# One load of TensorE's address registers for two batches, in the second pass of a graph layer

## The chip, the cores and the metric

The kernel runs on one core of a Trainium2 chip. The metric is the device time of one launch in microseconds. The engines of a core are named as in the profile: PE (TensorE's matmuls), PEld (its weight loads), DVE (VectorE), ACT (ScalarE), POOL (GpSimd) and SP (SyncE, which issues most transfers). A name with a "q" behind it is the engine's sequencer, which reads instructions, does register arithmetic, waits for semaphores and hands the work on.

## The reference

Four graph layers run one after the other on 3125 nodes of 128 features and 100000 edges (src, dst). Each is added to x, and the rows are normalised. The first layer, cut to what matters:

```python
ef = concatenate([x[src], x[dst], edge_attr_2], axis=-1)
h = ef @ W1 + b1
h = (h - mean(h, axis=0)) * rsqrt(var(h, axis=0) + 1e-5) * gamma + beta
msgs = relu(h) @ W2 + b2
sums = segment_sum(msgs, src, num_segments=n_nodes)
x = layernorm(2 * x + sums / (out_degree + 1))
```

The edited stage computes the sums by src of relu(h). W2 is applied afterwards, to the sums of the nodes and not to the edges.

## The kernel before, in words

**Tiles.** The edges lie sorted by src in tiles of 128, and the tiles are filled up to 806. The nodes are cut into 25 windows of 128. Each tile belongs to one window, a table in DRAM and then SBUF says which: `tab0`, three rows of 62 x 16 integers on partitions 0 to 2. A batch has B = 13 tiles and takes BP = 16 places of a row, so three places of each batch hold nothing. Row 1 holds the column of PSUM at which a tile's window begins.

**Layer 0** has two passes. The first (`stage_edge_mlp`, from line 1302) makes h of every edge, adds up the squares for the variance, and stores h (in DRAM `c`, a batch to 832 KB). The second (`stage_edge_sum`, the edited one, from line 1519) loads it again and adds it up by node.

**The second pass.** 62 batches run in 31 loop bodies of two, the first body peeled off. Even batches use the first half of each double buffer, odd ones the second.
- SP (line 1537) loads `c` of batch b into `c_in` as soon as the messages of batch b - 2 are made.
- VectorE makes the one-hot matrices of a batch's first nine tiles (line 1546: columns against the local node numbers), once batch b - 2 is summed; then the messages (line 1554), a maximum of c_in and a row of floors, once c_in is there.
- ScalarE makes the one-hots of the last four tiles: distances (line 1574) ahead, then one activation (line 1578) after batch b - 2 is summed. Behind its last batch it makes `pair_locs` (line 1584) for layer 1 and then copies its share of the sums out of PSUM (line 1587); VectorE copies the other share (line 1559).
- GpSimd only issues gathers for `pair_tiles` at the stage's start (line 1564).
- TensorE multiplies each tile's messages by its one-hot matrix into the accumulator in PSUM at the tile's window (line 1601). The program has one matmul for a tile; the profile shows two weight loads and two matmuls for each, as the operands are f32. The start column of the window comes from a register.

`some_offsets` (line 1261) reads n integers of a row into n registers of the engine's sequencer (line 1265). GROUPS (line 1218) cuts a batch into tiles 0 to 4, 4 to 7, 7 to 10 and 10 to 13, with a load of registers ahead of each group. `need` (line 1226) is a wait of the engine for a semaphore, `batches` (line 1234) and `peeled` (line 246) make the loop. The waits for one-hots and messages of a batch stand behind its first load of registers. All instructions of an engine pass its sequencer in the order in which they are written.

**Elsewhere.** Layer 1 (`stage_gcn`, line 1777) loads 8 registers a group by the same function, layer 2 (lines 2099, 2109 and 2110) 7 or 14, layer 3 (lines 2291 and 2292) 4 or 3. At the kernel's start GpSimd makes the counting rows and zeroes two tiles (lines 591 to 598), for which SP's load of x waits (line 569).

```python
GROUPS = [(0, 4), (4, 7), (7, 10), (10, 13)]
```

Of the kernel before, what the change touches and what calls it, by code (L numbers as in the profile page):

```python
# [19 lines left out]
ds = bass.ds  # L20

N, F, E, R = 3125, 128, 100000, 8
P = 128
NW = -(-N // P)
# [3 lines left out]
B = 13  # L28
BP = 16
# [200 lines left out]
def passed(S, **added):  # L230

    for name, k in added.items():
        S[name].n += k
# [29 lines left out]
def over_w(ap, w):  # L263

    return ap.unsqueeze(1).to_broadcast([P, w, F])
# [257 lines left out]
def stage_setup(nc, S, top, front, d, K):  # L523
# [15 lines left out]
    with Memory(nc) as m:  # L539
# [48 lines left out]
        @block.gpsimd  # L588
        def _(pool):
            step = Chain(pool, S["pool_steps"])  # L590
            nc.gpsimd.iota(K["col"][:, :], [[1, NKEY]], base=0, channel_multiplier=0,
                           allow_small_or_imprecise_dtypes=True).then_inc(S["iota_made"].sem, 1)
            nc.gpsimd.iota(K["row"][:, :], [[1, 1]], base=0, channel_multiplier=1,
                           allow_small_or_imprecise_dtypes=True).then_inc(S["iota_made"].sem, 1)
            nc.gpsimd.iota(K["tile_no"][:, :], [[1, BODY]], base=0, channel_multiplier=BODY,
                           allow_small_or_imprecise_dtypes=True).then_inc(S["iota_made"].sem, 1)
            nc.gpsimd.memset(K["X"][:, NW - 1:NWP, :], 0.0).then_inc(zeroed.sem, 1)
            nc.gpsimd.memset(K["w1c_wide32"][:, :, :], 0.0).then_inc(zeroed.sem, 1)

            step(nc.gpsimd.memset(pad[:, :, :], 0.0))  # L600
            step(nc.gpsimd.memset(pad[:, 0, 0:1], -1.0))
            nc.gpsimd.memset(pad[:, 1, 1:2], -1.0).then_inc(S["pad_made"].sem, 1)
            step.end()
# [614 lines left out]
GROUPS = [(0, 4), (4, 7), (7, 10), (10, 13)]  # L1218
# [7 lines left out]
def need(eng, signal, count, base=0):  # L1226

    if isinstance(count, int) and count <= 0 and not (isinstance(base, int) and base + count > 0):
        return  # L1230
    eng.wait_ge(signal.sem, signal.n + base + count)

def batches(eng, n_bodies, batch):

    def body(i, first):
        for h in range(2):
            batch(2 * i + h, h, i)
    peeled(eng, n_bodies, body)
# [21 lines left out]
def some_offsets(eng, row, at, n, top):  # L1261

    Memory.made += 1
    regs = [eng.alloc_register(name=f"some_{Memory.made}_{u}") for u in range(n)]
    eng.load(regs, row[:, ds(at, n)])
    return [eng.snap(r, donate=True, min_val=0, max_val=top) for r in regs]
# [7 lines left out]
def clear_acc(nc, K, psum):  # L1274

    for c in range(0, ACC, 512):
        last = nc.tensor.matmul(psum[:, c:c + 512], K["zeros"][:, 0:P], K["zeros"][:, :], start=True, stop=True)
    return last
# [240 lines left out]
def stage_edge_sum(nc, S, top, d, K):  # L1519

    with Memory(nc) as m:
        c = m.sb("c_in", [P, 2, B, F])
        msg = m.sb("messages", [P, 2, B, F])
        oh = m.sb("onehot", [P, 2, B, P])
        far = m.sb("distance", [P, 2, B - BY_VECTOR, P])
        tiles = m.sb("pair_tiles", [P, PC, P, REC0])
        acc = m.ps("acc", [P, 4096])
        block = m.block()
        c_in = (S["c_in0"], S["c_in1"])  # L1530
        bodies = T0 // BODY

        @block.sync
        def _(sp):
            def batch(b, h, i):
                need(sp, S["messages_made"], b - 1)
                sp.dma_start(c[:, h, :, :].rearrange("p t f -> p (t f)"),
                             d["c"][ds(b, 1), :, :].rearrange("o p f -> (o p) f")).then_inc(c_in[h].sem, 16)
            batches(sp, bodies, batch)

        @block.vector
        def _(v):
            def onehot(b, h):
                shape = [P, BY_VECTOR, P]
                need(v, S["summed"], b - 1)
                nc.vector.tensor_tensor(oh[:, h, 0:BY_VECTOR, :], K["col"][:, 0:P].unsqueeze(1).to_broadcast(shape),
                                        K["loc0"][:, ds(b * B, BY_VECTOR)].unsqueeze(2).to_broadcast(shape),
                                        ALU.is_equal).then_inc(S["onehot_made"].sem, 1)

            def batch(b, h, i):  # L1550

                onehot(b, h)
                need(v, c_in[h], 16 * (i + 1))
                nc.vector.tensor_tensor(msg[:, h, :, :], c[:, h, :, :], over_w(K["floor"][:, :], B), ALU.max)\
                    .then_inc(S["messages_made"].sem, 1)
            batches(v, bodies, batch)
            nc.vector.memset(K["ST"][:, ACC:], 0.0)
            v.wait_ge(S["summed"].sem, S["summed"].n + 2 * bodies)
            nc.vector.tensor_scalar(K["ST"][:, 0:HALF_OUT], acc[:, 0:HALF_OUT], K["one"][:, 0:1], None, ALU.mult)

        @block.gpsimd
        def _(pool):
            for j in range(PC):
                nc.gpsimd.indirect_dma_start(tiles[:, j, :, :].rearrange("p e c -> p (e c)"), None,
                                             d["rec0"][0:TILES * P, :].rearrange("(t e) c -> t (e c)", e=P),
                                             bass.IndirectOffsetOnAxis(ap=K["pair_tile"][:, j:j + 1], axis=0))\
                    .then_inc(S["tiles_in"].sem, 16)

        @block.scalar
        def _(act):  # L1570
            def batch(b, h, i):

                for u in range(BY_VECTOR, B):
                    nc.scalar.activation(far[:, h, u - BY_VECTOR, :], K["col"][:, 0:P], ACT.Abs, scale=-1.0,
                                         bias=K["loc0"][:, ds(b * B + u, 1)]).then_inc(S["distance_made"].sem, 1)
                need(act, S["distance_made"], (B - BY_VECTOR) * (b + 1))
                need(act, S["summed"], b - 1)
                nc.scalar.activation(oh[:, h, BY_VECTOR:B, :], far[:, h, :, :], ACT.Relu, scale=-1.0, bias=K["ones"][:, 0:1])\
                    .then_inc(S["rest_made"].sem, 1)
            batches(act, bodies, batch)  # L1580
            act.wait_ge(S["tiles_in"].sem, 16 * PC)
            for k in range(2):
                for j in range(PC):
                    nc.scalar.activation(K["pair_locs"][:, k, j, :], tiles[:, j, :, k], ACT.Identity,
                                         bias=K["pair_base"][:, k, j:j + 1])
            act.wait_ge(S["summed"].sem, S["summed"].n + 2 * bodies)
            nc.scalar.activation(K["ST"][:, HALF_OUT:ACC], acc[:, HALF_OUT:ACC], ACT.Copy, scale=K["one"][:, 0:1])

        @block.tensor
        def _(pe):  # L1590
            clear_acc(nc, K, acc)

            def batch(b, h, i):
                for g, (s, e) in enumerate(GROUPS):
                    win = some_offsets(pe, K["tab0"][1:2, :], b * BP + s, e - s, (NW - 1) * P)
                    if g == 0:
                        need(pe, S["onehot_made"], b + 1)
                        need(pe, S["rest_made"], b + 1)
                        need(pe, S["messages_made"], b + 1)
                    for u in range(s, e):  # L1600
                        last = nc.tensor.matmul(acc[:, ds(win[u - s], P)], msg[:, h, u, :], oh[:, h, u, :], start=False,  # L1601
                                                stop=True, skip_group_check=True)
                last.then_inc(S["summed"].sem, 1)
            batches(pe, bodies, batch)
    n = 2 * bodies
    passed(S, messages_made=n, summed=n, onehot_made=n)
# [926 lines left out]
```

## Time and profile before

| | us |
|---|---|
| median of 3 runs | 7672.66 |
| lowest and highest | 7670.03, 7673.53 |
| the profiled execution's own time | 7681.53 |
| its span in the profile | 7679.8 |

The profile holds one execution, and its span is 1.7 us shorter than that execution's time. Its page gives busy times by engine; questions to the trace give the records of a line or a tile, the order of time in a stretch, and busy times by stretch. All stretches are in us from the span's start. Each stage is a block, and the engines meet at its end before the next begins.

### The profile page before, as it was taken

The numbers are of one execution on the slowest core, as the hardware profiler recorded it, in microseconds if no ns is written. First come the engines' busy times: TensorE is split into PE (matmuls) and PEld (weight loads), VectorE is DVE, ScalarE is ACT, GpSimd is POOL, SyncE is SP. The second block draws the span as 40 slices with busy tenths as digits, with TensorE's granted clock in tenths as the row PEclk, the third lists the DMA queues.
The fourth block names the chain that finished last, engine by engine and source line by source line (L and its number), as shares of the span: only waits on it lengthen the run. The fifth ranks groups of instructions, "written<-read, shape, count | busy, mean of one in ns | idle before, by whom it ended". The sixth has DMA issues, their size and how long they took to land. (4 is left out here: it accounts for less than half of the span.)

```text
span 7679.8 us, 95643 instructions
## 1 busy us (share of the span) xinstructions
PE 4121.9 (54%) x24285; PEld 3515.2 (46%) x24286; DVE 3702.3 (48%) x8367; ACT 1044.4 (14%) x2174; POOL 4621.7 (60%) x4811
## 2 busy tenths in 40 slices
PE   1045835565667688577777832334433334555554
PEld 0023625555555577467666632333333332445453
DVE  8999786666655577734444322222222222233233
ACT  1000002222223433211111100000000001111111
POOL 4777767777720100067777477776677773776771
PEclk6555556666689799766666766666666665777777
DMA  2000003333354100122222322222222221222220
GB/s 69 10 2 2 2 4 103 104 106 107 107 149 156 36 0 0 43 81 52 52 52 52 101 52 52 52 52 63 92 52 52 52 52 43 57 58 53 57 58 25
DMA packets 422876, 443.80 MB, mean 58 GB/s; under 512 B 313978, under 2 KB 330450, under 8 KB 422542
## 3 DMA queue, kind: packets, MB, share of 16 engines
q0 software_dynamic: 152688, 264.85, 13.7%
q1 hardware_dynamic: 261154, 124.92, 6.0%
q10 hardware_dynamic: 8928, 52.83, 1.8%
q8 instruction: 40, 0.66, 0.0%
q14 instruction: 66, 0.54, 0.0%
HBM read 340.09 MB, written 108.53 MB: 58 GB/s over the span
## 5 line engine op out<-in xcount | busy, mean ns | idle before, releaser
L1997 POOL DMA_INDIRECT Y_rows<-scratch_Y,rel_rows x2352 | 2261.8, 962 | 1488.6 <-DMA scratch_Y<-Y_window 772.4
L2114 PE MATMUL acc<-Y_rows,onehot 128*128 x5040 | 980.0, 382 | 1438.7 <-SPq L1947 1352.5
L2114 PEld LDWEIGHTS acc<-Y_rows,onehot 128*128 128x128 f32 x5040 | 945.8, 293 | 1466.8 <-issue 1466.7
L2046 DVE TENSOR_SCALAR onehot<-col,loc,edge_weight 128x128 f32<-128x128 f32 x2520 | 667.2, 367 | 1532.0 <-PE acc L2114 1516.7
L2225 POOL DMA_INDIRECT T_rows<-scratch_T,dir_rows x784 | 755.7, 964 | 340.4 <-issue 246.0
L1343 POOL DMA_INDIRECT Q_rows<-scratch_Q,rows x806 | 764.3, 948 | 267.5 <-issue 222.9
L915 POOL DMA_INDIRECT scratch_rec<-scatter_recs,scatter_rows x782 | 773.3, 989 | 250.3 <-issue 231.4
L1495 PE MATMUL psum_h<-PN,onehotT 128*128 x1612 | 519.1, 463 | 410.4 <-ACT attr_termsT L1450 212.8
L1495 PEld LDWEIGHTS psum_h<-PN,onehotT 128*128 128x128 f32 x1612 | 421.1, 320 | 474.0 <-issue 437.6
L2317 PE MATMUL acc<-w1e_wide,attrT 112*128 112x128 f32 x1568 | 300.7, 348 | 372.8 <-DVE messages L2247 342.8
L2317 PEld LDWEIGHTS acc<-w1e_wide,attrT 112*128 112x128 f32 x1568 | 265.4, 253 | 399.0 <-DVE messages L2247 354.7
L2247 DVE TENSOR_TENSOR messages<-acc,T_rows 128x512 f32<-128x512 f32 x224 | 140.0, 625 | 634.3 <-DMA T_rows<-scratch_T,dir_rows 322.8
L1786 PE MATMUL acc<-H,blocks 128*128 x2816 | 393.0, 283 | 0.0
L2102 PE MATMUL acc<-inv_count,onehotT 128*128 x1680 | 304.2, 317 | 140.6 <-ACT onehotT L1971 140.6
L2102 PEld LDWEIGHTS acc<-inv_count,onehotT 128*128 128x128 f32 x1680 | 293.5, 270 | 164.9 <-issue 164.9
L2298 PE MATMUL acc<-messages,onehot 128*128 x1680 | 300.6, 332 | 88.0 <-issue 87.8
L1786 PEld LDWEIGHTS acc<-H,blocks 128*128 128x128 f32 x2816 | 344.3, 193 | 0.0
L2298 PEld LDWEIGHTS acc<-messages,onehot 128*128 128x128 f32 x1680 | 263.3, 237 | 119.7 <-issue 117.2
L1177 PE MATMUL count_psum<-onehot_key,onehot_local 100*128 100x225 bf16 x1000 | 206.6, 392 | 185.3 <-DVE onehot_key L1054 185.3
L1360 DVE TENSOR_TENSOR c<-psum_h,Q_rows 128x512 f32<-128x512 f32 x248 | 140.8, 589 | 332.3 <-PE psum_h L1498 197.4
L2032 DVE TENSOR_TENSOR onehot_relation<-col,edge_types 128x112 f32<-128x112 f32 x60 | 16.5, 275 | 583.1 <-ACT inv_rows L1974 583.1
L1601 PE MATMUL acc<-onehot,messages 128*128 128x128 f32 x1612 | 245.4, 292 | 92.1 <-issue 88.7
(462 smaller groups left out, 6571.1 us busy)
## 6 DMA issues: line engine op xcount, KB each, us to landing
scratch_c<-c_gamma ACTq DMA_DIRECT2D x62, 832.0 KB
c_in<-scratch_c SPq DMA_DIRECT2D x62, 832.0 KB, 4.5
scratch_Y<-Y_window SPq DMA_DIRECT2D x75, 512.0 KB, 2.6
Y_rows<-scratch_Y,rel_rows POOLq DMA_INDIRECT x2352
slots<-scratch_rec SPq DMA_DIRECT2D x806, 2.0 KB
Q_rows<-scratch_Q,rows POOLq DMA_INDIRECT x806
T_rows<-scratch_T,dir_rows POOLq DMA_INDIRECT x784
scratch_rec<-scatter_recs,scatter_rows POOLq DMA_INDIRECT x782
```

What stands on the lines that cost most here:

```text
L915: nc.gpsimd.indirect_dma_start(d["rec0"][:, :], bass.IndirectOffsetOnAxis(ap=idx_ring[0:parts, h, k:k + 1], axis=0), rec_ring[0:parts, h, ...
L1343: nc.gpsimd.indirect_dma_start(q[:, h, u, :], None, d["Q"][:, :], bass.IndirectOffsetOnAxis(ap=idx[:, h, u:u + 1], axis=0))\
L1495: nc.tensor.matmul(o, ohT[:, g % 2, (u - s) * P:(u - s + 1) * P], K["PNf"][:, ds(win[u], F)], start=True, stop=False)
L1601: last = nc.tensor.matmul(acc[:, ds(win[u - s], P)], msg[:, h, u, :], oh[:, h, u, :], start=False, stop=True, skip_group_check=True)
L1786: last = nc.tensor.matmul(acc[:, ds(dst[u], P)], blocks[:, g % 2, u * P:(u + 1) * P], H[:, ds(src[u], F)], start=False, stop=True, skip_gr ...
L1997: nc.gpsimd.indirect_dma_start(rows[:, to, :], None, table, bass.IndirectOffsetOnAxis(ap=K["rel_rows"][:, t:t + 1], axis=0))\
L2046: made = nc.vector.tensor_scalar(oh[:, h, u, :], K["col"][:, 0:P], loc[:, t], K["weight"][:, t], ALU.is_equal, ALU.mult)
L2102: made = nc.tensor.matmul(ps_r[:, (u - s) * R:(u - s + 1) * R], ohT[:, (u - s) * P:(u - s + 1) * P], K["inv_count"][:, ds(win_r[u - s], R) ...
L2114: added = nc.tensor.matmul(ps[:, ds(win[u], P)], oh[:, h, u, :], rows_f[:, ds(at[u], F)], start=False, stop=True, skip_group_check=True)
L2225: nc.gpsimd.indirect_dma_start(rows[:, b % 2, u, :], None, table, bass.IndirectOffsetOnAxis(ap=K["dir_rows"][:, t:t + 1], axis=0))\
L2298: last = nc.tensor.matmul(acc[:, ds(win[u - s], P)], oh[:, h, u, :], msg_f[:, ds(at[u - s], F)], start=False, stop=True, skip_group_check= ...
L2317: last = nc.tensor.matmul(bank[:, (u - s) * F:(u - s + 1) * F], attrT[0:w, h, int(k), :], K["w1e_wide"][0:w, half, u - PARTS_T[k][0], :], ...
```

## The change

The loop body of two batches loads the registers of both at once, 32 places of row 1 of `tab0` from a place that is a multiple of 32, of which 26 hold a tile's column. The load stands ahead of the even batch; the odd batch uses registers 16 to 28 of the same load. The waits for one-hots and messages stay ahead of each batch's matmuls. As the empty places are now read too, GpSimd zeroes `tab0` at the kernel's start. The order of the matmuls is the same. Layer 1's code stays at 8 registers a group.

```diff
@@ stage_setup, GpSimd
             nc.gpsimd.iota(K["tile_no"][:, :], [[1, BODY]], base=0, channel_multiplier=BODY,
                            allow_small_or_imprecise_dtypes=True).then_inc(S["iota_made"].sem, 1)
+            nc.gpsimd.memset(K["tab0"][:, :], 0)
             nc.gpsimd.memset(K["X"][:, NW - 1:NWP, :], 0.0).then_inc(zeroed.sem, 1)
@@ stage_edge_sum, TensorE
+            wins = None
+
             def batch(b, h, i):
-                for g, (s, e) in enumerate(GROUPS):
-                    win = some_offsets(pe, K["tab0"][1:2, :], b * BP + s, e - s, (NW - 1) * P)
-                    if g == 0:
-                        need(pe, S["onehot_made"], b + 1)
-                        need(pe, S["rest_made"], b + 1)
-                        need(pe, S["messages_made"], b + 1)
-                    for u in range(s, e):
-                        last = nc.tensor.matmul(acc[:, ds(win[u - s], P)], msg[:, h, u, :], oh[:, h, u, :], start=False,
-                                                stop=True, skip_group_check=True)
+                nonlocal wins
+                if h == 0:
+                    wins = some_offsets(pe, K["tab0"][1:2, :], i * (2 * BP), 2 * BP, (NW - 1) * P)
+                win = wins[h * BP:h * BP + B]
+                need(pe, S["onehot_made"], b + 1)
+                need(pe, S["rest_made"], b + 1)
+                need(pe, S["messages_made"], b + 1)
+                for u in range(B):
+                    last = nc.tensor.matmul(acc[:, ds(win[u], P)], msg[:, h, u, :], oh[:, h, u, :], start=False,
+                                            stop=True, skip_group_check=True)
                 last.then_inc(S["summed"].sem, 1)
```

## Rows read from the trace of the kernel before

**Rows 1.** The page's first line.
```profile
span 7679.8 us, 95643 instructions
```

**Rows 2.** Stretch: us, busy of PE, PEld, DVE, ACT, POOL, clock, DMA, GB/s.
```profile
2300.00:2400.00 100.00, 72.77 (x481) 59.24 (x482) 58.22 (x38) 35.41 (x94) 0.00 (x0) 1.00 0.48 161
```

**Rows 3.** Records of line 1601: count, ns min/median/max, first and last start.
```profile
L1601 PE MATMUL acc<-onehot,messages x1612: 274/275/576, 2194.3 to 2528.1; 128*128 128x128 f32 x180
...
  issue: 226.6, 485
```

**Rows 4.** Timeline, 2380 to 2390: start, us, what, idle before and releaser.
```profile
2381.52 0.93 PE L1601 MATMUL acc<-onehot,messages 128*128 128x128 f32 x6 [0.36 <-issue]
...
2382.59 1.36 DVE L1546 TENSOR_TENSOR onehot<-col,loc 128x1152 f32<-128x1152 f32 x1 [2.40 <-PE acc L1601]
...
2382.71 1.15 PE L1601 MATMUL acc<-onehot,messages 128*128 128x128 f32 x8 [0.26 <-issue]
...
2383.87 1.89 DVE L1554 TENSOR_TENSOR messages<-c_in,floor 128x1664 f32<-128x1664 f32 x1
...
2388.31 1.15 PE L1601 MATMUL acc<-onehot,messages 128*128 128x128 f32 x8 [0.60 <-issue]
```

**Rows 5.** Records of line 1265, 2380.5 to 2382.3: the loads of three and of four registers.
```profile
L1265 PEldq TENSOR_LOAD <-tab x2: 339/556/774, 2380.6 to 2381.9; - x2
```

**Rows 6.** Records of tile c_in, 2240 to 2510.
```profile
L1537 SPq DMA_DIRECT2D c_in<-scratch_c x49: 332/337/338, 2245.2 to 2505.0; - x49
...
DMA to landing us min/median/max: 4.2/4.4/4.7
```

**Rows 7.** Lines 1265 and 2114: 8 (pairs), 14 and 7 registers; issue in layer 2.
```profile
L1265 PEldq TENSOR_LOAD <-pairs x352: 587/592/600, 2618.5 to 3150.4; - x176
...
L1265 PEldq TENSOR_LOAD <-tab x2: 1334/1338/1342, 4516.9 to 4518.4; - x2
...
L1265 PEldq TENSOR_LOAD <-tab x2: 1339/1530/1722, 3612.6 to 3615.4; - x2
...
L2114 PEldq FUSED_REGOPS  x14: 55/55/60, 4514.3 to 4516.3; - x14
...
L2114 PE MATMUL acc<-Y_rows,onehot x12: 421/421/576, 4514.4 to 4516.9; 128*128 x12
```

**Rows 8.** Timeline at the stage's start.
```profile
2192.13 1.89 DVE L1554 TENSOR_TENSOR messages<-c_in,floor 128x1664 f32<-128x1664 f32 x1 [3.12 <-DMA c_in<-scratch_c]
...
2194.25 6.76 PEld L1601 LDWEIGHTS acc<-onehot,messages 128*128 128x128 f32 x40 [4.36 <-issue]
...
2195.21 1.88 DVE L1554 TENSOR_TENSOR messages<-c_in,floor 128x1664 f32<-128x1664 f32 x1
```

**Rows 9.** Lines 254, 1265 and 1601: TensorE's sequencer, 2386 to 2389.
```profile
L254 PEldq ALU_OP  x1: 32/32/32, 2387.0 to 2387.0; - x1
...
L1265 PEldq TENSOR_LOAD <-tab x1: 342/342/342, 2387.5 to 2387.5; - x1
...
L1601 PEldq FUSED_REGOPS  x4: 37/37/37, 2388.2 to 2388.6; - x4
```

**Rows 10.** Records of tile c_in, 2207 to 2208: batch 5's load.
```profile
L1537 SPq DMA_DIRECT2D c_in<-scratch_c x1: 333/333/333, 2207.2 to 2207.2; - x1
...
DMA to landing us min/median/max: 6.3/6.3/6.3
```

**Rows 11.** Timeline at the stage's end.
```profile
2517.68 0.72 ACT L1578 ACTIVATE onehot<-distance,ones 128x512 f32<-128x512 f32 x1 [3.43 <-PE acc L1601]
...
2518.31 9.22 ACT L1584 ACTIVATE pair_locs<-pair_tiles,pair_base 128x128 f32<-128x128 f32 x22
...
2528.42 1.82 DVE L1559 TENSOR_SCALAR ST<-acc,one 128x1536 f32<-128x1536 f32 x1 [7.38 <-PE acc L1601]
```

**Rows 12.** Timeline at the kernel's start.
```profile
1.68 0.83 POOL L598 MEMSET w1c_wide<- 84x896 f32 x1
...
3.56 0.42 SPq L568 DMA_DIRECT2D ea<-in_edge_attr  x1
```

## The prediction

> **What bounds the kernel now.** I read the page first: the profiled execution spans 7679.8 us [rows 1]. Each stage is a block of its own with its own limit, so I went to the edited one, layer 0's second pass. The stretch view shows it at full TensorE clock (1.00, the 2.4 GHz level) with TensorE's matmuls busy 72.77 of 100 us, VectorE 58.22, ScalarE 35.41 and the DMA engines 48% [rows 2]. Nothing is full, yet the pace is fixed. The records of line 1601 say why: 1612 matmuls, two for each of 806 tiles, from 2194.3 to 2528.1 us, and an engine idle for 226.6 us with "issue" as the cause, 485 times [rows 3]. In order of time [rows 4], the matmuls pause 0.26 to 0.60 us after each group of 3 or 4 tiles, and no other engine is named as the releaser.
>
> In that pause TensorE's sequencer is reading SBUF into its address registers. One load of three registers takes 0.774 us, one of four 0.339 us [rows 5]. A batch of 13 tiles has groups of 4, 3, 3, 3, so 0.34 + 3 x 0.77 = 2.7 us of loads. The sequencer has two jobs, these loads and the issue of tiles, and no load overlaps the issue of a tile. The sequencer is the bound, and VectorE waits for it (2.40 us before the one-hot at 2382.59, released by "PE acc") [rows 4]. A pair of batches takes (2505.0 - 2245.2) / 24 = 10.82 us, from the first and last of 49 issues of c_in [rows 6].
>
> **The price of the new load.** The eight loads of a pair (4, 3, 3, 3 twice) disappear, and one of 32 registers takes their place; the register operation ahead of each goes with it. No load of 32 stands in the trace. The nearest are: 8 registers 0.592, 14 registers 1.338, and 7 registers whose place is not a multiple of four 1.722 us [rows 7]. Lower end: a load that costs no more than that of 14, 1.34 us; an execution below that has no row to stand on. I take 2.11 because the load of 14 has the same aligned form.
>
> The Trainium skill (Runtime: NRT & Kernel Launch, section Instruction fetch mechanics) says that register loads cost about 200 ns per register even in bulk. It would give 6.4 us for 32 registers, and 10.7 us for a pair; this trace disagrees with it for aligned fours (0.339 us for four, 0.592 us for eight), and agrees roughly where registers are read singly.
>
> **The new pair of batches, step by step.** Zero is the first weight load of the even batch.
> - TensorE: 8 matmuls took 1.15 us and 6 took 0.93 [rows 4], so 0.11 each; 26 take 0.93 + 20 x 0.11 = 3.16 us. The sum signal reaches VectorE 0.15 us later (matmuls end at 2381.52 + 0.93 = 2382.45, the one-hot starts at 2382.59) [rows 4]: 3.3.
> - VectorE then makes the next even batch's one-hot, and 1.28 us after its start the messages start; they take 1.89 [rows 4]: 6.5. The odd batch's one-hot and messages follow at once; at the stage's start two messages with a one-hot between, none waiting, start 3.08 us apart (2192.13, 2195.21) [rows 8]. So the odd messages start at 4.6 + 3.08 = 7.7 and end at 9.56.
> - TensorE's sequencer sees them 0.14 later (messages end 2194.02, first weight load 2194.25, less 0.09 from a tile's register operation to its weight load) [rows 8], issues 13 tiles at 0.12 (four register operations from 2388.2 to 2388.6), and through the loop's branch reaches the next load 0.6 after the last one (loop's ALU operation 2387.0, one tile later than the last; load 2387.5) [rows 9]: 9.70 + 1.44 + 0.6 = 11.75.
> - The new load ends at 13.86; checks and waits of the even batch take 0.44 more (load at 2387.5 of 0.342, first matmul 2388.31) [rows 4, 9]: 14.3.
>
> This chain crosses two pairs, so a pair takes 14.3 / 2 = **7.15 us**. The sequencer alone would need 2.11 + 0.44 + 1.5 + 0.3 + 1.44 + 0.6 = 6.4; VectorE 2 x 3.08 = 6.2; TensorE 5.8. None of them is the bound alone: the wait for the odd batch's messages now ends last in the sequencer, and behind that wait stand 13 tiles, the branch and the load, on which the next even batch waits. The sequencer can run ahead of the matmuls: in layer 2 it had issued 14 tiles (28 matmuls) and gone on to its load while 12 matmuls had started [rows 7].
>
> The transfer is nearly late too. c_in is issued when the messages have freed its buffer, lands in 4.4 us (4.2 to 4.7) [rows 6], and the next messages take 1.89; with hand-overs of 0.2 (as 0.15 above) a buffer needs 6.5 to 6.8 us against 7.15. It stays hidden with about half a microsecond to spare, at an engine share of 0.48 x 10.82 / 7.15 = 0.73. ScalarE, 35.41 us busy of 100 now [rows 2], stays under 54%.
>
> **The ends.** The first five batches are bound by landings of 6.3 us and more beside the gathers of pair_tiles, which the edit does not move. Batch 5's buffer lands at 2207.2 + 6.3 = 2213.5 [rows 10], and its messages end near 2215.6. 28 pairs later batch 61's messages are made at 2215.6 + 28 x 7.15 = 2415.8; its matmuls start about 0.5 later, behind batch 60's, and end 3.16 after that, 2419.5. The tail changes cover: ScalarE's pair_locs work starts when batch 59 is summed and ends 9.85 later (2517.68 to 2527.53) [rows 11], hidden now by 10.8 us of matmuls, but only by 7.15 then. So ScalarE's copy of its share of the sums starts at 2419.5 - 7.15 + 9.9 = 2422.2 and, as long as VectorE's of 1.82 or a little shorter, ends at 2423.9; now the last copy ends at 2530.24 [rows 11]. Gain **106.3 us**.
>
> **The rest.** POOL's memset of tab0 (3 x 992) costs about 0.9 us, by 84x896 in 0.83 [rows 12]. It stands ahead of the two memsets for which SP's load of X waits; these end at 2.51 now and would at 3.4 us, SP is busy with its own issues until 3.98 [rows 12], so it costs nothing; without that cover it would be 0.9 us. VectorE's first steps wait for the counting rows, made before it. Layer 1's loads of 8 are unchanged, and its clock and data are as before. Each stage starts when the last one ends, so the gain is whole.
>
> The profiled execution took 7681.53 us, 0.12% above the median of 7672.66; from it the sum gives 7575, and from the median **7566 us**.
>
> **Rivals.**
> A. *The load costs per register* (the other side). Price 7.6 us as above; then the sequencer alone is the bound at 7.6 + 4.3 = 11.9 us for a pair against 10.82, 30 x 1.1 = 32 us slower: 7705. It decides from a load of 6.5 us on. For it: the loads of 3 and of off-grid 7 do cost that. Against: 8 and 14. Chance 0.05.
>
> A2. *Single reads that overlap a little*, a tenth to a fifth under the 0.235 us of each further register of the seven (an estimate): 6.1 to 6.9 us, within 0.2%. At 6.4 the sequencer needs 10.7 us a pair, 30 x 0.12 = 4 us gained: 7669. The rows speak for it as for A, and no row shows so low a price for a single read. Chance 0.05. The Trainium skill's 200 ns (Runtime: NRT & Kernel Launch, section Instruction fetch mechanics) is this case.
>
> B. *The transfer becomes the bound.* With issues 3.6 us apart in place of 5.4, a landing of 6.3 us as beside the gathers gives a slot of 0.17 + 6.3 + 1.95 = 8.4 us: 28 x 1.27 = 36 us of gain lost, 7602. Against: 161 GB/s at a share of 0.48 [rows 2] make 335 at full share, so 0.85 MB need 2.5 us of the engines. 0.06.
>
> C. *The edit doesn't do what it says*: registers don't suffice, or the load comes out as eight loads of four, 8 x (0.339 + 0.07 of hand-over) = 3.3 us. The pair takes 7.74: 7583. 0.08.
>
> D. *The odd wait doesn't hold the sequencer*, as VectorE runs further ahead than I think: 6.4 us a pair, 21 us more gain, 7545. 0.08.
> The forecast itself, from a load of 1.34 us (7555) to a landing half a microsecond slower (7580): 0.68.
>
> A measurement tells 0.2% (15 us) from no change. Faster: 0.90 (forecast, B, C, D), same: 0.05 (A2), slower: 0.05 (A). Range: 7542 to 7592, which takes in forecast, C and D (0.84) and leaves out A, A2 and B.
>
> **What would show it.** Right: one TensorE load of about 2.1 us for each pair, 31 in the stage; c_in issues 7.15 us apart by pairs; matmuls of a batch in one piece; VectorE busy near 90% of a steady stretch; a pause of weight loads before even batches of about 1.2 us and almost none before odd ones; landings still 4.4 us; ScalarE's copy later than VectorE's. Wrong: loads near 7 us (A), idle time of VectorE put down to c_in (B), several loads in a row (C), even batches right behind odd ones (D).

## The result, and the profile after

The changed kernel takes 7570.9 us (median of 4 runs, 7566.16 to 7572.89) against 7673.09 us: a ratio of 0.9867, 95% interval 0.985 to 0.9884. That is 102 us less; 106 were forecast. The profiled execution took 7566.16 us, its span is

```profile
span 7564.5 us, 95217 instructions
```

The stage, from its first c_in issue to the next stage's first transfer, took 2187.6 to 2530.5 before and takes 2187.2 to 2425.7 now: 342.9 and 238.5 us, so 104.3 us. The other 11 us between the two spans lie outside it: the remaining stages vary by more than that between executions of one program (below). The stretch of [rows 2], with the same columns:

```profile
2300.00:2400.00 100.00, 84.93 (x728) 82.33 (x728) 87.06 (x57) 52.61 (x141) 0.00 (x0) 1.00 0.71 239
```

Matmuls went from 72.77 to 84.93 us in 100 and VectorE from 58.22 to 87.06, at the same clock of 1.00 and with the transfers' share up from 0.48 to 0.71. The sequencer's loads in the stage, and the transfers from 2230 to 2410 (count, min/median/max, ns in the records and us for landings, first and last start):

```profile
L1266 PEldq TENSOR_LOAD <-tab x31: 2127/2136/2152, 2187.4 to 2412.4; - x31
...
L1538 SPq DMA_DIRECT2D c_in<-scratch_c x50: 332/335/338, 2231.4 to 2407.3; - x50
...
DMA to landing us min/median/max: 4.2/4.4/5.1
```

There are 31 loads of 2.136 us (forecast 2.11). A pair takes (2407.3 - 2231.4) / 24.5 = 7.18 us over that stretch, and 7.16 between issues of the same parity (forecast 7.15); landings stay at 4.4 us. Order of time over a little more than one pair (start, us, what, idle before and its releaser):

```profile
2300.50 6.07 PE L1605 MATMUL acc<-onehot,messages 128*128 128x128 f32 x52 [1.22 <-ACT onehot L1579]
2300.87 1.89 DVE L1555 TENSOR_TENSOR messages<-c_in,floor 128x1664 f32<-128x1664 f32 x1
...
2303.81 1.36 DVE L1547 TENSOR_TENSOR onehot<-col,loc 128x1152 f32<-128x1152 f32 x1 [1.05 <-PE acc L1605]
...
2305.09 1.88 DVE L1555 TENSOR_TENSOR messages<-c_in,floor 128x1664 f32<-128x1664 f32 x1
2306.67 0.72 ACT L1579 ACTIVATE onehot<-distance,ones 128x512 f32<-128x512 f32 x1 [1.08 <-PE acc L1605]
2306.89 1.35 DVE L1547 TENSOR_TENSOR onehot<-col,loc 128x1152 f32<-128x1152 f32 x1
...
2307.53 6.07 PE L1605 MATMUL acc<-onehot,messages 128*128 128x128 f32 x52 [0.96 <-ACT onehot L1579]
2308.15 1.89 DVE L1555 TENSOR_TENSOR messages<-c_in,floor 128x1664 f32<-128x1664 f32 x1
...
2314.82 3.39 PE L1605 MATMUL acc<-onehot,messages 128*128 128x128 f32 x28 [1.23 <-ACT onehot L1579]
```

Both batches' 52 matmuls now stand in one row of 6.07 us, with one pause of about 1 us before an even batch. VectorE makes the even one-hot 0.15 us after the even batch is summed, then even messages, odd one-hot and odd messages without a gap: the chain of the prediction. The odd messages of 2300.87 end at 2302.76, the load starts at

```profile
L1266 PEldq TENSOR_LOAD <-tab x1: 2129/2129/2129, 2304.9 to 2304.9; - x1
```

and 2304.95 + 2.13 + 0.44 = 2307.52 is where the next pair's matmuls start. Successive pairs start 7.03 and 7.29 us apart (2300.50, 2307.53, 2314.82): they are not alike, but two together take the 14.3 us of the chain. Here the view of releasers misleads: it puts the pause down to ScalarE's one-hot (2306.67 to 2307.39), which belongs to the odd batch. The engine that was last is the sequencer itself, with its load, and the timeline shows no row for that.

At the stage's end the tail came out as forecast: ScalarE's pair_locs outlast the matmuls, its copy starts 0.9 us after VectorE's has ended, and the next stage begins behind it.

```profile
2414.67 9.23 ACT L1585 ACTIVATE pair_locs<-pair_tiles,pair_base 128x128 f32<-128x128 f32 x22
...
2421.10 1.82 DVE L1560 TENSOR_SCALAR ST<-acc,one 128x1536 f32<-128x1536 f32 x1 [3.55 <-PE acc L1605]
2423.81 1.63 ACT L1588 ACTIVATE ST<-acc,one 128x1664 f32<-128x1664 f32 x1
2425.68 0.34 SPq L1637 DMA_DIRECT2D W<-in_L_gnn_W  x1
```

At the kernel's start the memset costs 0.91 us on GpSimd, and SP's load of x is issued at 4.19 us, with SP's own issue before it ending at 3.98, as in [rows 12].

```profile
1.43 0.91 POOL L597 MEMSET tab<- 3x992 int32 x1
...
3.56 0.42 SPq L568 DMA_DIRECT2D ea<-in_edge_attr  x1
...
4.19 0.89 SPq L570 DMA_DIRECT2D X<-in_x  x1
```

### The profile page after: what moved, and what is told of

Same layout as the page of the kernel before. It is cut to its first block and busy times, and to the rows that moved or that the text cites. A ratio compares the mean times of both kernels' runs of the same rounds, so it can differ in the third digit from the quotient of the medians.

```text
span 7564.5 us, 95217 instructions
## 1 busy us (share of the span) xinstructions
PE 4072.2 (54%) x24285; PEld 3501.8 (46%) x24286; DVE 3699.4 (49%) x8367; ACT 1043.9 (14%) x2174; POOL 4617.9 (61%) x4812
## 5 line engine op out<-in xcount | busy, mean ns | idle before, releaser
L1055 DVE TENSOR_TENSOR onehot_local<-prefix_psum,lo 100x1280 bf16<-100x1280 f32 (+1 forms) x123 | 255.5, 2077 | 52.4 <-PE count_psum L1189 52.4
```

The costliest lines, as they stand in the source:

```text
L1055: return nc.vector.tensor_tensor(to, col_ps[0:parts, 0:keys].unsqueeze(1).to_broadcast(shape), value[:, ds(t, n)].unsqueeze(2).to_broadcas ...
```

## The experiments

Medians are beside the kernel before on the same chip. For the stage and the pair I read each run's own trace; the medians can't tell 5 us apart (the changed kernel's program, which experiments 6 and 7 turned out to be as well, gave profiled executions of 7566, 7584 and 7569 us). A pair's time is the spacing of c_in's issues of equal parity in the steady stretch.

**1. A load for each batch** (e1_load13).

```diff
-                if h == 0:
-                    wins = some_offsets(pe, K["tab0"][1:2, :], i * (2 * BP), 2 * BP, (NW - 1) * P)
-                win = wins[h * BP:h * BP + B]
+                win = some_offsets(pe, K["tab0"][1:2, :], b * BP, B, (NW - 1) * P)
```

The memset goes as well.

> The changed kernel, but each batch loads its own 13 registers (a place divisible by 16) in one load ahead of its waits; no memset of tab0. Theory (price by reads, and the chain over two pairs through the odd messages): such a load is four reads, 1.10 us as in layer 0's first pass, and only the even batch's load stands behind the odd wait, so 2T = 9.56 + 0.14 + 1.44 + 0.6 + 1.10 + 0.44 = 13.3, a pair 6.65 us, and with c_in's buffer needing 6.5 to 6.8 rather 6.7: about 12 us faster than the changed kernel, near 7559 us. Rival (what pays is the number of stops of the sequencer): two loads for a pair in place of one cost, a pair 7.3 to 7.6 us, 7575 to 7583.

Measured: 7561.6 us, ratio 0.9852 (0.9835 to 0.9868); the stage 229.6 us, a pair 6.75 us. The loads, and the stretch of [rows 2]:

```profile
L1265 PEldq TENSOR_LOAD <-tab x62: 1092/1107/1123, 2192.5 to 2412.2; - x62
...
2300.00:2400.00 100.00, 93.63 (x773) 88.24 (x772) 93.90 (x60) 55.75 (x149) 0.00 (x0) 1.00 0.76 252
```

The sequencer's loads take as long in sum as in the changed kernel, 62 x 1.11 = 68.7 us against 31 x 2.14 = 66.3, and it stops twice as often, yet the stage is 6.5 to 9 us shorter (the changed kernel's took 236.1 to 238.5 in three profiles). Where a load stands is what counts: the odd batch's load now runs while the sequencer would wait for the odd messages. So the sum of the sequencer's loads is not the bound by itself. The load behind that wait fell by 1.03 us and the pair by 0.41, close to the half that a chain over two pairs gives; but the half is not shown by this run, as a cycle of one buffer stands right there and would also stop a larger fall (matmuls 3.3, one-hot 1.28, messages 1.89, hand-over 0.23: 6.7 us).

**2. The same four loads, on the grid of fours** (e2_fours), an edit of the kernel before.

```diff
-                for g, (s, e) in enumerate(GROUPS):
+                for g, (s, e) in enumerate([(0, 4), (4, 8), (8, 12), (12, 13)]):
```

> The kernel before, with the groups of the second pass cut at 4, 8 and 12: four loads for a batch as before, of 4, 4, 4 and 1 registers, each beginning at a multiple of four. Theory (price by reads): loads of 0.34, 0.34, 0.34 and 0.31 us, 1.33 us for a batch in place of 2.67, the sequencer still the bound, a pair 10.82 - 2.7 = 8.1 us, 30 x 2.7 = 80 us faster than before: 7593 us. Rival (the number of loads and stops counts, not what they read): no change, 7673 us.

Measured: 7593.35 us, ratio 0.9898 (0.9882 to 0.9915); the stage 263.2 us, a pair 8.06 us. The 248 loads of before, no longer of 0.77 us:

```profile
L1265 PEldq TENSOR_LOAD <-tab x248: 301/332/348, 2188.0 to 2446.4; - x124
```

As many loads and stops as before, and 80 of the 104 us gained in the stage. Most of the cost lay in their reads, not in their number.

**3. The large load off the grid** (e3_singles).

```diff
-                    wins = some_offsets(pe, K["tab0"][1:2, :], i * (2 * BP), 2 * BP, (NW - 1) * P)
+                    wins = some_offsets(pe, K["tab0"][1:2, :], i * (2 * BP) + 1, 2 * BP - 1, (NW - 1) * P)
```

> The changed kernel, but the one load of a pair begins a place later and takes 31 registers (each tile is then added at the window of the next place, so the sums are not the reference's). Theory (fours on the grid are one read, all else one by one): 0.31 + 30 x 0.235 = 7.4 us for the load, a pair 7.4 + 4.3 = 11.7 us with the sequencer alone as the bound, 26 us slower than before: 7699 us. Rival (a load of many is cheap as such): 2.1 us, as the changed kernel, 7571 us.

Measured: 7762.22 us, ratio 1.0115 (1.0098 to 1.0132); the stage 426.8 us, a pair 13.65 us. The load is as forecast, and it sharpens the rule of fours: places 4 to 31 of it hold seven fours that begin on the grid, and yet all 31 registers cost 0.236 us each. It is the load's own start that has to be a multiple of four. The pair is 2 us longer than forecast. Loads, then stretches of one pair (us; PE, PEld, DVE, ACT, POOL; clock, DMA share, GB/s), then TensorE's sequencer and weight loads in two parts of it:

```profile
L1266 PEldq TENSOR_LOAD <-tab x31: 7300/7310/7357, 2187.8 to 2597.1; - x31
...
2304.00:2306.00 2.00, 1.53 (x7) 1.54 (x8) 0.00 (x0) 0.00 (x0) 0.00 (x0) 0.50 0.79 326
2306.00:2308.00 2.00, 2.00 (x13) 2.00 (x13) 0.00 (x0) 0.00 (x0) 0.00 (x0) 0.60 0.00 0
2308.00:2310.00 2.00, 2.00 (x20) 2.00 (x20) 0.75 (x1) 0.86 (x2) 0.00 (x0) 1.00 0.00 0
...
L1605 PEldq FUSED_REGOPS  x13: 37/37/37, 2304.4 to 2305.9; - x13
L1605 PEld LDWEIGHTS acc<-onehot,messages x10: 285/333/333, 2304.5 to 2306.3; 128*128 128x128 f32 x10
...
L1605 PEldq FUSED_REGOPS  x9: 37/37/37, 2307.6 to 2309.4; - x9
```

Two things stretch it. After the pause of 6.1 us the granted clock is 0.50, the 1.2 GHz level, and only at 2307.6 does it return to 1.00; the 52 matmuls take 7.54 us in place of 6.07. And the sequencer can't issue all it wants: with 13 tiles issued (2305.9) the tenth weight load, so the fifth tile, has just started (2306.3), and once the clock is back a register operation follows every 0.22 us (2307.6 to 2309.4), the pace of the matmuls, and no longer every 0.12. It ran eight tiles ahead and no more. So the next load starts 5.9 us after the pair's first weight load, in place of the 3.8 that 26 tiles at 0.12, the odd batch's waits and the branch would need.

**4. Less for VectorE** (e4_vector7).

```diff
-BY_VECTOR = 9
+BY_VECTOR = 7
```

> The changed kernel with 7 in place of 9 of a batch's one-hots made by VectorE, and 6 in place of 4 by ScalarE. Theory (the chain passes twice through VectorE's one-hot and messages): the one-hot falls from 1.36 to 1.06 us, 2T by 0.6, a pair from 7.16 to 6.86 us: 8 us faster than the changed kernel, 7563 us. Rival (the sequencer's own work of load, issue and branch is the bound): no change, 7571 us; if ScalarE's 2.85 us a batch came late: slower.

Measured: 7569.06 us, ratio 0.986 (0.9844 to 0.9877), not to be told from the changed kernel's; its trace tells more. A pair takes 7.01 us against 7.16, and the stage 234.6 us.

```profile
2299.59 1.09 DVE L1547 TENSOR_TENSOR onehot<-col,loc 128x896 f32<-128x896 f32 x1 [1.18 <-PE acc L1605]
...
2303.26 6.07 PE L1605 MATMUL acc<-onehot,messages 128*128 128x128 f32 x52 [0.92 <-DVE messages L1555]
```

The one-hot fell by 0.27 us, which makes 6.9 for the pair by the chain; it took 7.01. VectorE's speed does reach the pair, though the load and the issue are the same, so the sequencer isn't the bound by itself. The half not gained: the odd batch's issue now comes earlier against the matmuls, and the loop's branch stands 0.23 us after the last tile in place of 0.12, which would fit the limit on running ahead again.

**5. Both edits** (e5_load13_vector7).

> One load of 13 registers for each batch, and VectorE makes 7 in place of 9 one-hots of a batch. With one load of 13 alone a pair took 6.75 us. Theory (there the cycle of one buffer was left, matmuls 3.3, one-hot 1.28, messages 1.89, hand-over 0.23 = 6.7): it falls by 0.27 to 6.4, and c_in's buffer (landing 4.45, messages 1.89, hand-overs 0.2) becomes the bound at 6.5 to 6.6: about 5 us faster than with 9 one-hots, 7557 us. Rival (c_in's buffer is the bound of 6.75 already): no change, 7562 us. ScalarE, at 2.8 us a batch and later with its last one-hots, may give 1 us back at the end.

Measured: 7551.11 us, ratio 0.9846 (0.9832 to 0.9859), the best median of all, though its interval overlaps that of the first experiment; the stage 223.2 us, a pair 6.63. Waits in 2220 to 2420 (who waited for whom, us in total, times, longest):

```profile
PEld acc L1599 <- issue: 16.9, 41, 0.5
PE acc L1599 <- issue: 5.5, 16, 0.4
PE acc L1599 <- DVE messages L1554: 4.0, 12, 0.4
```

The pair fell by 0.12 us, not by 0.27, and VectorE is never recorded as waiting for c_in. So c_in's buffer is not shown to be the bound that I named; what ends last is split between messages and the sequencer ("issue"), and I can't say which holds the rest.

**6 and 7. A load that nothing uses** (e6_extra13, e7_twice). Ahead of the load of 32 stood one more, of 13 or of 32 registers.

> The changed kernel with a further load of 13 registers, which nothing uses, ahead of each load of 32: 1.1 + 0.1 us more of loads for a pair. Theory (the load lies in a chain over two pairs): a pair grows by half of it, from 7.16 to 7.75 us (the sequencer alone would need 7.6), 17 us slower than the changed kernel, 7588 us. Rival (the sequencer is the bound by itself): by all of it, to 8.35 us, 34 us slower, 7605 us.

> The changed kernel with the load of 32 registers made twice for each pair. Loads of 4.3 us. Theory: the sequencer alone is now the bound, 4.3 + 0.1 + 4.3 = 8.7 us a pair, or more as far as TensorE's clock falls in its pause and its full queue holds the sequencer, as with the load of 7.3 us, where a pair took 13.65 in place of 11.6: between 8.7 and 9.7 us. Rival (chain over two pairs alone): 7.16 + 1.1 = 8.3 us.

Measured: 7569.15 (ratio 0.9864, 0.9849 to 0.9879) and 7569.25 us, a pair 7.16 in both. The loads of the first of them:

```profile
L1266 PEldq TENSOR_LOAD <-tab x31: 2128/2134/2150, 2193.5 to 2416.2; - x31
```

31 loads, as many as in the changed kernel, and 31 in the second too: the unused ones are not in the program. The runs decide nothing on the theories; they are the changed kernel twice more, with stages of 236.1 and 236.4 us, while 7326 to 7346 us lie outside the stage.

**8 and 9. More load behind the odd wait** (e8_used13, e9_used_twice).

```diff
                 if h == 0:
+                    even = some_offsets(pe, K["tab0"][1:2, :], i * (2 * BP), B, (NW - 1) * P)
                     wins = some_offsets(pe, K["tab0"][1:2, :], i * (2 * BP), 2 * BP, (NW - 1) * P)
+                    wins[0:B] = even[0:B]
```

In the ninth `even` has 2 * BP registers.

> The unused loads of the two kernels before were not in their programs (31 loads in the stage, as in the changed kernel), so they were the changed kernel again. Here the even batch takes its registers from a load of 13 of its own, the odd batch from the load of 32 behind it, both ahead of the even batch: 1.2 us more of loads for a pair. Theory (the load lies in a chain over two pairs): a pair grows by half, from 7.16 to 7.75 us (the sequencer alone: 7.6), 17 us more in the stage than the changed kernel. Rival (the sequencer is the bound by itself): by all of it, to 8.35 us, 34 us more.

> As the last, with two loads of 32, the even batch taking its registers from the first and the odd batch from the second: 4.3 us of loads. Theory: the sequencer alone is the bound, 4.3 + 0.1 + 4.3 = 8.7 us a pair, or up to 9.7 as far as its full queue holds it behind slower matmuls, as with the load of 7.3 us. Rival (chain over two pairs alone): 8.3 us.

Measured: the eighth 7627.74 us, ratio 0.9945 (0.9929 to 0.9962), the stage 298.4 us, a pair 9.39; the ninth 7679.12 us in one run, the stage 349.6 us, a pair 11.11. Both are past what either theory gave. The eighth, one load of each size, then stretches of two pairs one after the other:

```profile
L1266 PEldq TENSOR_LOAD <-tab x2: 1101/1619/2137, 2301.8 to 2302.9; - x2
...
2305.00:2311.00 6.00, 5.48 (x49) 5.49 (x50) 4.09 (x4) 2.32 (x7) 0.00 (x0) 1.00 0.78 281
2313.00:2316.00 3.00, 2.34 (x12) 2.35 (x12) 2.06 (x2) 0.58 (x2) 0.00 (x0) 0.65 0.82 284
2316.00:2320.00 4.00, 4.00 (x32) 4.00 (x32) 1.40 (x2) 1.51 (x5) 0.00 (x0) 0.84 0.61 213
```

Its matmuls, each row a whole pair or most of one:

```profile
2305.52 6.07 PE L1607 MATMUL acc<-onehot,messages 128*128 128x128 f32 x52 [2.08 <-DVE onehot L1547]
...
2313.66 6.58 PE L1607 MATMUL acc<-onehot,messages 128*128 128x128 f32 x42 [2.08 <-DVE onehot L1547]
```

Its pairs come in two lengths. At full clock the loads of successive pairs start 8.14 us apart (2301.77 and 2309.92): 4.85 + 3.3, so outside its loads the sequencer needs 4.85 us a pair, where I had taken 4.3. That is 0.98 us over the changed kernel's 7.16 for 1.16 us more of load: neither the half nor all. The next starts 9.77 us later (2319.69), with a clock of 0.65 after a pause of 2.1 us. The pauses before even batches are alike; whether the clock falls behind them is not, and three pairs of four take the long form. In the changed kernel, with pauses of 1.0 to 1.2 us, the clock is 1.00 throughout its steady stretch. So what I meant as a test of half against all tells less than planned: in the first step (2.1 to 3.3 us of loads) the sequencer's full queue and then the clock take over. That a link reaches the pair only in part is supported by experiments 1 and 4, and the half itself by the links read in the changed kernel's timeline; no run measures it alone.

## Why the prediction was right, and where not

**The bound and the price.** The sequencer's loads set the pace before, and the price goes by reads of four for a load that begins on the grid: 2.136 us measured for 2.11, 7.31 for 31 off the grid against 7.4 expected, 0.33 for four and 0.30 for one. Experiment 2 separates reads from stops. For these loads the measurement decides: 0.236 us a register where read singly, 0.067 for 32 on the grid. The prediction's rule of the Trainium skill (Runtime: NRT & Kernel Launch, section Instruction fetch mechanics), some 200 ns a register even in bulk, is near the first and three times the second. It stands there beside the registers that the runtime loads at a launch, while this kernel's integers lie in SBUF; no run here tests it for those.

**The chain over two pairs.** 14.3 us forecast, 2 x 7.16 measured, each link at its place: load start 2.2 us after the odd messages, as forecast, first matmul 0.44 after the load. Experiments 1 and 4 moved one link each, and the pair followed by 0.41 of 0.52 and 0.15 of 0.27 us.

**The transfer.** Landings stayed at 4.4 us with a share of 0.71 (0.73 forecast). Rival B had no part; in the stretch shown, VectorE doesn't wait for c_in.

**The start was mis-sized by a little.** Batch 5's messages end at 2215.87, which is 28.7 us after the stage's first issue; forecast were 28.0 (2215.6 from 2187.6). And the transfers beside the gathers now leave TensorE a pause of 3 us, and the pair behind it runs slower, which the sum did not hold. The stretches of that pause and that pair, and the pair's matmuls:

```profile
2210.00:2213.00 3.00, 0.01 (x1) 0.00 (x0) 2.09 (x2) 1.89 (x5) 0.00 (x0) 0.99 0.33 134
2213.00:2221.00 8.00, 7.64 (x52) 7.45 (x52) 5.95 (x4) 2.11 (x6) 0.00 (x0) 0.79 0.64 213
...
2213.04 7.64 PE L1605 MATMUL acc<-onehot,messages 128*128 128x128 f32 x52 [3.03 <-DVE messages L1555]
```

The clock is 0.79, the matmuls take 7.64 us for 6.07, and the next load begins 1 us later than the chain has it. The two, 0.7 and 1 us, are most of the difference between 106.3 and 104.3 us in this execution. The two repeats (experiments 6 and 7) had gains of 106.7 and 106.5 in the stage: there the longest pause behind the first pair was 2.1 and 1.5 us, with the clock at 1.00 behind it. So the sum's start holds in the executions in which the clock does not fall.

**The steps that failed** carry the rivals, not the forecast. "The sequencer alone would need ... 6.4" and rival A's 4.3 us of other work took the run-ahead as free. It is 8 tiles, and with the queue full the sequencer goes at the pace of the matmuls: outside its loads it needs 4.85 us a pair at full clock (8.14 - 3.29, experiment 8), and 6.3 and more behind a pause that lets the clock fall (13.65 - 7.31, experiment 3). The row from which the prediction took the run-ahead shows its end too. The 14 tiles of layer 2 [rows 7] were issued like this (the kernel before, records from 4514 to 4516.2, then to 4516.32):

```profile
L2114 PEldq FUSED_REGOPS  x13: 55/55/60, 4514.3 to 4516.0; - x13
...
L2114 PEldq FUSED_REGOPS  x14: 55/55/60, 4514.3 to 4516.3; - x14
L2114 PEld LDWEIGHTS acc<-Y_rows,onehot x10: 287/333/333, 4514.4 to 4516.3; 128*128 128x128 f32 x10
```

Thirteen come 0.14 us apart, the fourteenth 0.3 us behind them, when the tenth weight load, so the fifth tile, has started: eight are waiting and it is the next, as in experiment 3. The records before the change could have given the limit. So "it decides from a load of 6.5 us on" is wrong: loads of 4.3 us in sum already come out at 7679 us (one run), no gain at all. By the same account rival A2, 4 us gained with a load of 6.4, would have been slower than before, and rival A's time of 7705 near the 7762 of experiment 3. Rival C priced a pair with loads of 3.3 us at 7.74; experiment 8 took 9.39 there and 7627.74 us in all, outside the stated range that was to take in this rival. The range was safe only because the load came out at 2.1 us.

**The rest.** The memset cost nothing where it stands. The tail lost what was said: ScalarE's copy ended 2.5 us after VectorE's.

## What to carry to other kernels

A load of registers from SBUF on TensorE's sequencer costs by its reads: begin it on a multiple of four and round up, and put it where the sequencer would wait anyway, ahead of a semaphore wait rather than behind one. Price a serial step by the chain that it stands in, and ask how far the sequencer can run ahead before its queue holds it. A pause of TensorE has a second price once the clock falls behind it: in experiment 8 a load 1.16 us longer made a pair 1 us longer where the clock stayed, and 2.6 us longer where it fell.

## What was unexpected of the hardware

- The run-ahead of TensorE's sequencer ends: 13 tiles issued when the fifth had started, and at full clock then one tile every 0.22 us in place of 0.12 (experiment 3).
- Reading by fours depends on where the load begins, and not on where its registers lie: 31 from place 1 took 7.31 us, 32 from place 0 2.136 (experiment 3).
- Clock by pause, in steady pairs with the same matmuls between: 1.0 to 1.2 us, clock 1.00 throughout; 2.1 us, full in one pair of four and 0.65 over 3 us in the others (experiment 8); 6.1 us, 0.50 over the next 2 us in the pair shown (experiment 3).
